# Numerators of a linear attention, from one block matmul per head pair to two matmuls per pair on 64 rows of the array each

## The chip, the cores and the metric

The kernel runs on one core of a Trainium2 chip. The metric is the device time of one execution in microseconds (us), as the median of several runs. TensorE does the matmuls, VectorE (DVE) and ScalarE (ACT) the elementwise work and the reads of PSUM, GpSimd (POOL) some subtractions, and SyncE (SP) issues most DMAs. PSUM has eight banks of 512 fp32 columns in 128 partitions.

## The reference

One layer on 625 rows of 1,024 features: a layer norm, then a graph attention (four heads) and a linear attention (sixteen heads) side by side, added to the input, then a second layer norm and a product with ternary weights. The change touches the linear attention alone:

```python
q = jax.nn.elu(q) + 1.0
k = jax.nn.elu(k) + 1.0
kv = jnp.einsum('bnhd,bnhf->bhdf', k, v)
k_sum = k.sum(axis=1)
numerator = jnp.einsum('bnhd,bhdf->bnhf', q, kv)
denominator = jnp.einsum('bnhd,bhd->bnh', q, k_sum)[..., None] + 1e-06
attn = (numerator / denominator).reshape(b, s, dm)
return attn @ w_o
```

There are 16 heads of 64 features, so 8 pairs of heads. Per head, `kv` is 64 x 64 and `k_sum` 64 x 1; the kernel holds them together as 64 x 65.

## The kernel before

The 625 rows are five tiles of P = 125 rows (`t` from 0 to 4). All large products are made in three passes of fp32r (`three_pass`, L1246 to L1248) for accuracy; the numerators are plain fp32 matmuls, and each of those leaves two load records and two matmul records in a trace.

The order of work on every engine is written out by hand; engines wait for one another on counting semaphores. On TensorE the part around the change runs as follows.

1. `kv` (L1422): for each half of the heads, 80 small matmuls. The first head of a pair is written to PSUM partitions 0 to 63 and the second to 64 to 127, each on 64 columns of the array. This happens twice, once in each turn of a loop over `j`.
2. DVE copies the results to `kv_blocks` (L1056, L1057), with the two heads of a pair on the diagonal of a 128 x 130 block: columns 0 to 63 and 128 are the first head's, 64 to 127 and 129 the second's, and the rest is zero (GpSimd clears it, L358).
3. The q projection: 16 units of weights (`i`), two for each pair `r`. Its results become `q_t` (DVE and ACT, signalled by `q_ready`), features in partitions, a pair of heads per 128 partitions.
4. `numerator(t, b)` (L1427): tile t, chunk b of the pairs (three, three and two pairs, `PB`), one matmul for each pair: `q_t` of the tile is loaded as the 128 x 125 stationary operand, and the 130 columns of the pair's block are moved through. Chunk b goes to PSUM bank 7 - b. The first tile's chunks stand behind units 8 and 12 of the q projection and in the first product; those of the other tiles follow one another.
5. `attention(t, parts)` on DVE (L1072): for each chunk an addition of epsilon to the denominators, a reciprocal, and two multiplications (one per head of the pairs) into `rows`.
6. `attn_transposes(t, b)` on TensorE (L1443) turns `rows` into banks 4 and 5, ACT (L585) makes `act_hi` of it and DVE `act_lo` (`attn_split`, L1101, signalled by `attn_lo`).
7. `product(t, ...)` (L1481): the product with `w_o` in three passes. The numerators and transposes of the next tile stand between the products of this one.

Behind all five products come the second layer norm's last statistics, the quantisation and the ternary product (L1559).

Of the kernel before, what the change touches and what calls it, by code (L numbers as in the profile page):

```python
# [5 lines left out]
def gps_layer(nc, x, edges, a_lr, weights, ffn_weights, bias, out):  # L6
# [11 lines left out]
    ds = bass.ds  # L18
# [48 lines left out]
    with ctx:  # L67
# [61 lines left out]
        tern = at("tern", [128, KT, D], fp8, TERN)  # L129
        kv_blocks = at("kv_blocks", [128, NPAIR, PAIR + 2], f32, KVO)  # L130
        counts = at("counts", [P, NT, N], i16, CNT)
# [123 lines left out]

        PB = [3, 3, 2]
        def parts_of(t):
# [80 lines left out]
        def _(pool):  # L338
# [17 lines left out]
            for s in range(QUAD):  # L356
                lo_unit(s, s)
            pool.memset(kv_blocks[:], 0.0).then_inc(kv_zero, 1)  # L358
            pool.wait_ge(w_lo_z, ZU)
# [282 lines left out]
        def _(dve):  # L642
# [373 lines left out]
            for j in range(2):  # L1016
                dve.wait_ge(up, 1)
                dve.wait_ge(el_free, j * 2 + 2)
                scores(0, j)
                scores(1, j)  # L1020
                probs(0, j)
                late = [(nt, a) for nt in range(NT) for a in range(2)]
                if j == 0:
                    dve.wait_ge(alr_late_in, 2 * 16)
                else:
                    for nt in range(NT):
                        z_low(1, nt)
                for u in range(UPS):
                    if u == PHI_UNIT:
                        for nt in range(NT):  # L1030
                            phi_min(j, nt)
                    take(u, j)
                    if u + 2 < UPS:
                        scores(u + 2, j)
                    if u + 1 < UPS:
                        probs(u + 1, j)
                    if PHI_UNIT <= u < PHI_UNIT + NT:
                        phi_end(j, u - PHI_UNIT)
                    elif j == 0:
                        nt, a = late.pop(0)  # L1040
                        z_dots(1, nt, [a])
                    add_gat(u, j)

                if j == 0:
                    for nt, a in late:
                        z_dots(1, nt, [a])
                    dve.wait_ge(el, Z_CH * NT * ELS + 1)
                    diagonals(1)
                for b in range(2):
                    dve.wait_ge(kv_done, j * 2 + (b + 2))  # L1050
                    dve.wait_ge(kv_zero, 1)
# [19 lines left out]

            def attention(t, parts):  # L1072

                for b in parts:
                    dve.wait_ge(num_done, 3 * t + b + 1)
                    src, dv = num_of(b), den_of(t, b)
                    dve.tensor_scalar(dv, src[:, :, PAIR:PAIR + 2], DEN_EPS, None, ALU.add).then_inc(at_den, 1)
                for b in parts:
                    dve.wait_ge(at_den, 3 * t + b + 1)
                    dve.reciprocal(den_of(t, b), den_of(t, b)).then_inc(at_rec, 1)  # L1080
                for b in parts:
                    dve.wait_ge(at_rec, 3 * t + b + 1)
                    if t >= 2 and b == 0:
                        dve.wait_ge(attn_t, 2 * (t - 1))
                    src, dv, n = num_of(b), den_of(t, b), PB[b]
                    dst = rows[:, t % 2, 3 * b * PAIR:(3 * b + n) * PAIR].rearrange("p (r f) -> p r f", f=PAIR)
                    for h in range(2):
                        dve.tensor_tensor(dst[:, :, h * DK:(h + 1) * DK], src[:, :, h * DK:(h + 1) * DK],
                                          dv[:, :, h:h + 1].broadcast_to([P, n, DK]), ALU.mult).then_inc(attn_ready, 1)

            def num_of(b):
                return ps[:P, 7 - b, :PB[b] * (PAIR + 2)].rearrange("p (r f) -> p r f", f=PAIR + 2)

            def den_of(t, b):
                return den[:, t % 2, 6 * b:6 * b + 2 * PB[b]].rearrange("p (r h) -> p r h", h=2)

# [12 lines left out]
            for r in range(NPAIR):  # L1109
# [3 lines left out]
                if r == 4:  # L1113
                    attention(0, [0])
                elif r == 6:
                    attention(0, [1])
                for h, (_, kept) in enumerate(HALVES):
# [65 lines left out]

            attention(0, [2])
            attn_split(0, 1)
            for t in range(NT):
                if t + 1 < NT:
                    attention(t + 1, range(3))
# [54 lines left out]
        def _(pe):  # L1243
# [133 lines left out]
            with pe.Fori(0, 2) as j:  # L1377
                for g in range(2 * KT):
# [10 lines left out]
                    if g == EL_STEP:  # L1389
                        pe.wait_ge(count_out, 8)  # L1390

                        for a in range(2):
                            pe.wait_ge(diag_ready, j * 2 + (a + 1))
                            if a == 0:
                                pe.wait_ge(kv_free, j * 8 + 1)
                            else:
# [29 lines left out]

            def numerator(t, b):  # L1427

                if t > 0 and b < 2:
                    pe.wait_ge(attn_ready, 6 * t)  # L1430
                elif t > 0:
                    pe.wait_ge(attn_lo, 2 * t)
                for r in range(3 * b, 3 * b + PB[b]):
                    if t == 0:
                        pe.wait_ge(q_ready, 2 * r + 1)
                    elif t == 1 and r == 0:
                        pe.wait_ge(q_ready, 2 * NPAIR)
                    i = r - 3 * b
                    last = pe.matmul(ps[:P, 7 - b, i * (PAIR + 2):(i + 1) * (PAIR + 2)],  # L1439
                                     q_t[:, r, t * P:(t + 1) * P], kv_blocks[:, r, :], start=True, stop=True)  # L1440
                last.then_inc(num_done, 1)

            def attn_transposes(t, b):  # L1443
                pe.wait_ge(attn_ready, 6 * t + 4 + 2 * b)
                if t > 0:
# [7 lines left out]
            for i in range(NU):  # L1453
# [16 lines left out]
                if i == 8:  # L1470
                    pe.wait_ge(kv_free, 2 * 8 + 1)
                    pe.wait_ge(agg_free, NUNIT + 1)
# [34 lines left out]
            product(0, 1, 2, H)  # L1507
            numerator(1, 0)
            numerator(1, 1)
            numerator(1, 2)  # L1510
            product(0, 0, H, KT)
# [4 lines left out]
            for t in range(1, NT):  # L1516
                if t + 1 < NT:
                    for b in range(3):
                        numerator(t + 1, b)
                product(t, 0, 0, KT)  # L1520
# [107 lines left out]
```

## Time and profile before

| | |
|---|---|
| median of 3 runs | 423.76 us (423.61 to 423.92) |
| the profiled execution's own time | 422.14 us |
| its span, first to last instruction | 420.3 us |
| TensorE busy | 401.2 us (95%) |
| DVE, ACT, POOL busy | 328.0, 180.2, 107.0 us |
| mean granted clock of TensorE | 1.000 of full speed |

Busy time of an engine is the union of its instructions' times; a matmul's end is modelled, and matmuls overlap, so the distance from start to start is what one costs in a stream. The profiled execution took 1.84 us more than its span, and 1.62 us less than the median of the runs.

### The profile page before, as it was taken

What the parts mean: (1) busy time and instruction counts of PE and PEld (TensorE: products, weight loads), DVE (VectorE), ACT (ScalarE), POOL (GpSimd) and SP (SyncE); (2) the same over time, 40 slices, a digit from 0 to 9 for tenths busy, and PEclk for the clock granted to TensorE, in tenths of its full rate; (3) what the DMA queues carried; (4) which work ended last, traced back from release to release, by engine and by line L of the source; (5) the groups of instructions that cost most, each with busy time, mean ns of one, the idle gap of its engine ahead of it and who ended that gap; (6) DMA issues with size and microseconds to landing.
All of it is one profiled execution on the core that took longest, in us unless ns stands there. A gap on an engine that the chain in (4) does not pass through costs nothing.

```text
span 420.3 us, 7315 instructions
## 1 busy us (share of the span) xinstructions
PE 401.2 (95%) x2478; PEld 344.4 (82%) x2478; DVE 328.0 (78%) x876; ACT 180.2 (43%) x315; POOL 107.0 (25%) x96
## 2 busy tenths in 40 slices
PE   2599999999999999999999999999999999999996
PEld 1477778898888788888888888999999888888864
DVE  7989999979859799765977997166979467667695
ACT  2665464226446554533366544343443122212441
POOL 4500000000422222213322222285795002220230
PEclk9999999999999999999999999999999999999999
DMA  7924662311122111111221101346765200000026
GB/s 211 278 94 131 195 173 83 101 51 38 51 75 53 50 50 29 49 51 50 75 50 51 42 33 50 123 113 216 218 186 176 73 2 0 2 0 0 2 60 186
DMA packets 19747, 36.47 MB, mean 87 GB/s; under 512 B 2632, under 2 KB 3132, under 8 KB 19718
## 3 DMA queue, kind: packets, MB, share of 16 engines
q1 hardware_dynamic: 17442, 32.05, 26.3%
q10 hardware_dynamic: 2276, 4.05, 3.4%
q8 instruction: 16, 0.26, 0.3%
q14 instruction: 13, 0.11, 0.1%
HBM read 33.54 MB, written 2.56 MB: 86 GB/s over the span
## 4 chain that ended last, share of the span: by engine, by line
PE 83%; DVE 9%; ACT 3%; DMA 3%; issue 1%; ACTq 0%; SPq 0%; DVEq 0%
PE ps L1246 22%; PE ps L1247 22%; PE ps L1248 22%; PE ps L1559 4%; DMA f_raw<-in_ffn_weights 3%; PE ps L1385 2%; PE ps L1364 2%; PE ps L1439 2%; DVE bn L805 1%; PE ps L1422 1%; PE ps L1400 1%; PE ps L1448 1%; ACT w_hi L398 1%; DVE k_sb L956 1%; ACT f_raw L423 1%
## 5 line engine op out<-in xcount | busy, mean ns | idle before, releaser
L353 POOL TENSOR_TENSOR w_lo<-w_raw,w_hi 128x512 fp32r<-128x512 f32 x36 | 48.1, 1340 | 214.1 <-ACT w_hi L398 124.0
L1246 PE MATMUL ps<-w_hi,act_hi 128*125 128x512 f32 x240 | 97.6, 407 | 1.1 <-ACT counts L501 0.7
L1247 PE MATMUL ps<-w_lo,act_hi 128*125 128x512 f32 x240 | 94.9, 396 | 0.0
L1248 PE MATMUL ps<-w_hi,act_lo 128*125 128x512 f32 x240 | 94.7, 395 | 0.0
L398 ACT ACTIVATE w_hi<-w_raw 128x512 fp32r<-128x512 f32 x52 | 32.5, 631 | 55.5 <-PE ps L1248 54.2
L1246 PEld LDWEIGHTS ps<-w_hi,act_hi 128*125 128x125 f32 x240 | 44.8, 187 | 11.2 <-issue 1.3
L1248 PEld LDWEIGHTS ps<-w_hi,act_lo 128*125 128x125 f32 x240 | 44.6, 186 | 11.4
L1247 PEld LDWEIGHTS ps<-w_lo,act_hi 128*125 128x125 f32 x240 | 44.7, 186 | 9.5
L1246 PE MATMUL ps<-act_hi,w_hi 128*128 128x312 f32 (+1 forms) x128 | 39.7, 310 | 0.0
L1247 PE MATMUL ps<-act_lo,w_hi 128*128 128x312 f32 (+1 forms) x128 | 39.1, 306 | 0.0
L1248 PE MATMUL ps<-act_hi,w_lo 128*128 128x312 f32 (+1 forms) x128 | 39.1, 306 | 0.0
L1246 PE MATMUL ps<-wo_hi,act_hi 128*125 128x512 f32 (+1 forms) x88 | 33.7, 383 | 0.0
L1247 PE MATMUL ps<-wo_lo,act_hi 128*125 128x512 f32 (+1 forms) x88 | 33.0, 375 | 0.0
L1248 PE MATMUL ps<-wo_hi,act_lo 128*125 128x512 f32 (+1 forms) x88 | 32.9, 374 | 0.0
L391 POOL TENSOR_TENSOR x_sb<-x_sb,bias_sb 125x256 f32<-125x256 f32 x20 | 14.6, 763 | 66.1 <-ACT normed L609 56.0
L1000 DVE TENSOR_TENSOR pt_lo<-ps,pt_hi 125x625 fp32r<-125x625 f32 x20 | 16.2, 810 | 15.5 <-ACT pt_hi L544 15.5
L1246 PE MATMUL ps<-z_parts,pt_hi 125*125 x100 | 28.1, 281 | 0.0
L1247 PE MATMUL ps<-z_parts,pt_hi 125*125 x100 | 28.0, 280 | 0.0
L1248 PE MATMUL ps<-z_parts,pt_lo 125*125 x100 | 28.0, 280 | 0.0
L375 POOL TENSOR_TENSOR wo_lo<-w_raw,wo_hi 128x512 fp32r<-128x512 f32 x16 | 23.7, 1486 | 12.0 <-ACT wo_hi L565 12.0
L544 ACT ACTIVATE pt_hi<-ps 125x625 fp32r<-125x625 f32 x20 | 13.9, 694 | 28.6 <-PE ps L1385 28.6
L1247 PEld LDWEIGHTS ps<-act_lo,w_hi 128*128 128x128 f32 x128 | 24.3, 190 | 0.0
(202 smaller groups left out, 836.2 us busy)
## 6 DMA issues: line engine op xcount, KB each, us to landing
w_raw<-in_weights SPq DMA_DIRECT2D x80, 256.0 KB, 2.8
f_raw<-in_ffn_weights SPq DMA_DIRECT2D x18, 256.0 KB, 3.4
f_raw<-in_ffn_weights ACTq DMA_DIRECT2D x14, 256.0 KB, 2.9
x_sb<-in_x SPq DMA_DIRECT2D x5, 448.0 KB
out<-x_sb SPq DMA_DIRECT2D x9, 224.0 KB
alr_first<-in_a_lr SPq DMA_DIRECT2D x1, 448.0 KB
bias_sb<-in_bias SPq DMA_DIRECT2D x1, 448.0 KB
x_sb<-in_x SPq DMA_DIRECT2D x5, 52.0 KB
```

The costliest lines, as they stand in the source:

```text
L353: pool.tensor_tensor(w_lo[:, s, :], w_raw[:, s, :], w_hi[:, s, :].bitcast(f32), ALU.subtract).then_inc(w_ready, 1)
L375: pool.tensor_tensor(wo_lo[:, k, c * CH:(c + 1) * CH], w_raw[:, stream_o(i) % QUAD, :], wo_hi[:, k, c * CH:(c + 1) * CH].bitcast(f32), ALU ...
L391: pool.tensor_tensor(x_sb[:, t, sl], x_sb[:, t, sl], bias_sb[:, sl], ALU.add).then_inc(biased, 1)
L398: act.activation(w_hi[:, slot, :], w_raw[:, slot, :], ACT.Copy).then_inc(w_hi_ready, 1)
L544: act.activation(pt_hi[:], pt_ps[:P, 0:NT, :P], ACT.Copy).then_inc(pt_hi_ready, 1)
L1000: dve.tensor_tensor(pt_lo[:], pt_ps[:P, 0:NT, :P], pt_hi[:].bitcast(f32), ALU.subtract).then_inc(pt_ready, 1)
L1246: pe.matmul(dst, a[0], b[0], start=first, stop=False)
L1247: pe.matmul(dst, a[0], b[1], start=False, stop=False)
L1248: return pe.matmul(dst, a[1], b[0], start=False, stop=last)
L1364: last = pe.matmul(flat[:, ds(unit_at[u], SPART)], onehot_d[slot][:, g, :, t], onehot_s[slot][:, g, :, t], start=False, stop=False)
L1385: last = pe.transpose(pt_ps[:P, s, :P], prob[:, u % 2, s * P:(s + 1) * P], ident[:P, :P])
L1559: last = pe.matmul(ps[:P, part_bank(t, i), :hi - lo], quant_t[:, t % 2, k, :P], tern[:, k, lo:hi], start=k == 0, stop=k == KT - 1)
```

## The change

Before, a pair of heads is one matmul with 128 rows of weights. After, seven of the eight pairs are two matmuls each. The first head's uses partitions 0 to 63 of `q_t` as its stationary operand, that is rows 0 to 63 of the array, and writes its 65 columns to bank 7; the second head's uses rows 64 to 127 and writes to bank 6. Seven times 65 columns fit in a bank and eight do not, so the eighth pair stays a block of 128 rows and 130 columns (`kv_last`) and writes to bank 5. DVE now copies `kv` as it lies in PSUM (`kv_heads`), one copy where there were four, and two more copies fill the eighth pair's block. From the second tile on a tile's numerators are one chunk with one signal: TensorE waits once ahead of it for all three banks, and DVE reads a whole tile with three additions, one reciprocal and three multiplications. The first tile keeps its three chunks.

```diff
-        kv_blocks = at("kv_blocks", [128, NPAIR, PAIR + 2], f32, KVO)
+        kv_heads = at("kv_heads", [128, NPAIR, DK + 1], f32, KVO)
+        kv_last = at("kv_last", [128, 2 * (DK + 1)], f32, KVO + 2112)
...
-        PB = [3, 3, 2]
+        CHUNKS = [(0, 3), (3, 6), (6, NPAIR)]
+        IN_BANK = CH // (DK + 1)
+
+        def chunk_of(t, b):
+            return CHUNKS[b] if t == 0 else (0, NPAIR)
+
+        def chunks(t):
+            return 0 if t == 0 else len(CHUNKS) - 1 + t
+
+        def attn_ops(t):
+            return 0 if t == 0 else 2 * len(CHUNKS) + 1 + 3 * (t - 1)
...
-            pool.memset(kv_blocks[:], 0.0).then_inc(kv_zero, 1)
+            pool.memset(kv_last[:], 0.0).then_inc(kv_zero, 1)
...
-                    dve.wait_ge(kv_zero, 1)
-                    for h in range(2):
-                        rws = slice(h * DK, (h + 1) * DK)
-                        src = ps[rws, 5 + b, :2 * (DK + 1)].rearrange("p (r f) -> p r f", f=DK + 1)
-                        dst = kv_blocks[rws, ds(j * HP + 2 * b, 2), :]
-                        dve.tensor_copy(dst[:, :, h * DK:(h + 1) * DK], src[:, :, :DK]).then_inc(kv_free, 1)
-                        dve.tensor_copy(dst[:, :, PAIR + h:PAIR + h + 1], src[:, :, DK:DK + 1]).then_inc(kv_free, 1)
+                    dve.tensor_copy(kv_heads[:, ds(j * HP + 2 * b, 2), :],
+                                    ps[:, 5 + b, :2 * (DK + 1)].rearrange("p (r f) -> p r f", f=DK + 1)).then_inc(kv_free, 1)
+                    if j * HP + 2 * b + 2 == NPAIR:
+                        dve.wait_ge(kv_zero, 1)
+                        for h in range(2):
+                            rws = slice(h * DK, (h + 1) * DK)
+                            dve.tensor_copy(kv_last[rws, h * (DK + 1):(h + 1) * (DK + 1)],
+                                            ps[rws, 5 + b, DK + 1:2 * (DK + 1)]).then_inc(kv_free, 1)
...
+            def attention(t, b=0):
+
+                r0, r1 = chunk_of(t, b)
+                held = den[:, t % 2, :].rearrange("p (r h) -> p r h", h=2)
+                dst = rows[:, t % 2, :].rearrange("p (r h f) -> p r h f", h=2, f=DK)
+                pieces = []
+                for h in range(2):
+                    n = min(r1, IN_BANK) - r0
+                    src = ps[:P, 7 - h, r0 * (DK + 1):(r0 + n) * (DK + 1)].rearrange("p (r f) -> p r f", f=DK + 1)
+                    pieces.append((src, held[:, r0:r0 + n, h:h + 1], dst[:, r0:r0 + n, h, :], n))
+                if r1 > IN_BANK:
+                    src = ps[:P, 5, :2 * (DK + 1)].rearrange("p (h f) -> p h f", f=DK + 1)
+                    pieces.append((src, held[:, IN_BANK, :].rearrange("p (h o) -> p h o", o=1), dst[:, IN_BANK, :, :], 2))
+
+                dve.wait_ge(num_done, chunks(t) + b + 1)
+                for src, dv, _, _ in pieces:
+                    dve.tensor_scalar(dv, src[:, :, DK:DK + 1], DEN_EPS, None, ALU.add).then_inc(at_den, 1)
+                dve.wait_ge(at_den, attn_ops(t) + 2 * b + len(pieces))
+                dve.reciprocal(held[:, r0:r1, :], held[:, r0:r1, :]).then_inc(at_rec, 1)
+                dve.wait_ge(at_rec, chunks(t) + b + 1)
+                if t >= 2:
+                    dve.wait_ge(attn_t, 2 * (t - 1))
+                for src, dv, to, n in pieces:
+                    dve.tensor_tensor(to, src[:, :, :DK], dv.broadcast_to([P, n, DK]), ALU.mult).then_inc(attn_ready, 1)
...
-            def numerator(t, b):
-
-                if t > 0 and b < 2:
-                    pe.wait_ge(attn_ready, 6 * t)
-                elif t > 0:
+            def numerator(t, b=0):
+
+                def head(r, h):
+                    return pe.matmul(ps[:P, 7 - h, r * (DK + 1):(r + 1) * (DK + 1)], q_t[h * DK:(h + 1) * DK, r, t * P:(t + 1) * P],
+                                     kv_heads[h * DK:(h + 1) * DK, r, :], start=True, stop=True)
+
+                r0, r1 = chunk_of(t, b)
+                if t > 0:
+                    pe.wait_ge(attn_ready, attn_ops(t))
                     pe.wait_ge(attn_lo, 2 * t)
...
+                if t == 0:
+                    pe.wait_ge(q_ready, 2 * (r1 - 1) + 1)
+                elif t == 1:
+                    pe.wait_ge(q_ready, 2 * NPAIR)
+                for r in range(r0, min(r1, IN_BANK)):
+                    head(r, 0)
+                    last = head(r, 1)
+                if r1 > IN_BANK:
+                    last = pe.matmul(ps[:P, 5, :2 * (DK + 1)], q_t[:, IN_BANK, t * P:(t + 1) * P], kv_last[:],
+                                     start=True, stop=True)
                 last.then_inc(num_done, 1)
```

The rows that follow are program rows (line, operation, output and inputs, size, semaphores waited for). Lines after the change are 13 to 15 higher, so L1259 to L1261 are the three passes that were L1246 to L1248. First TensorE, between the products of the second tile: the numerators of the third tile, before,

```order
L1248 MATMUL ps<-wo_hi,act_lo 125x512
L1439 MATMUL ps<-kv_blocks,q_t 125x130 [waits attn_ready]
L1439 MATMUL ps<-kv_blocks,q_t 125x130 x2
L1439 MATMUL ps<-kv_blocks,q_t 125x130 [waits attn_ready]
L1439 MATMUL ps<-kv_blocks,q_t 125x130 x2
L1439 MATMUL ps<-kv_blocks,q_t 125x130 [waits attn_lo]
L1439 MATMUL ps<-kv_blocks,q_t 125x130
L1246 MATMUL ps<-wo_hi,act_hi 125x512 [waits q_ready,attn_lo]
```

and after:

```order
L1261 MATMUL ps<-wo_hi,act_lo 125x512
L1443 MATMUL ps<-kv_heads,q_t 125x65 [waits attn_lo,attn_ready]
L1443 MATMUL ps<-kv_heads,q_t 125x65 x13
L1458 MATMUL ps<-kv_last,q_t 125x130
L1259 MATMUL ps<-wo_hi,act_hi 125x512 [waits q_ready,attn_lo]
```

Eight matmuls of 130 columns became fourteen of 65 and one of 130, and the wait for `attn_lo`, which stood ahead of the seventh pair, stands ahead of the first.

Next TensorE in the first tile's last chunk, inside the first product, after the change (before, this was two rows of L1439 that wait for `q_ready`):

```order
L1261 MATMUL ps<-wo_hi,act_lo 125x512
L1443 MATMUL ps<-kv_heads,q_t 125x65 [waits q_ready]
L1443 MATMUL ps<-kv_heads,q_t 125x65
L1458 MATMUL ps<-kv_last,q_t 125x130
L1259 MATMUL ps<-wo_hi,act_hi 125x512 [waits w_ready]
```

Here the matmuls on 64 rows come and go for a single pair; the first tile's other two chunks have six such matmuls each, with full-height matmuls on both sides.

Last DVE, the third tile's normalisation, before,

```order
L1077 TENSOR_SCALAR den<-ps 125x6 [waits num_done] x2
L1077 TENSOR_SCALAR den<-ps 125x4 [waits num_done]
L1080 RECIPROCAL den<-den 125x6 [waits at_den] x2
L1080 RECIPROCAL den<-den 125x4 [waits at_den]
L1088 TENSOR_TENSOR rows<-ps,den 125x3x64 [waits attn_t,at_rec]
L1088 TENSOR_TENSOR rows<-ps,den 125x3x64
L1088 TENSOR_TENSOR rows<-ps,den 125x3x64 [waits at_rec]
L1088 TENSOR_TENSOR rows<-ps,den 125x3x64
L1088 TENSOR_TENSOR rows<-ps,den 125x2x64 [waits at_rec]
L1088 TENSOR_TENSOR rows<-ps,den 125x2x64
```

and after:

```order
L1101 TENSOR_SCALAR den<-ps 125x7 [waits num_done]
L1101 TENSOR_SCALAR den<-ps 125x7
L1101 TENSOR_SCALAR den<-ps 125x2
L1103 RECIPROCAL den<-den 125x16 [waits at_den]
L1108 TENSOR_TENSOR rows<-ps,den 125x7x64 [waits attn_t,at_rec]
L1108 TENSOR_TENSOR rows<-ps,den 125x7x64
L1108 TENSOR_TENSOR rows<-ps,den 125x128
```

Twelve instructions became seven; they cover the same columns.

## Rows read from the trace of the kernel before

**Rows 1.** Busy time, share and instructions of each engine, whole span.

```profile
PE 401.2 (95%) x2478; PEld 344.4 (82%) x2478; DVE 328.0 (78%) x876; ACT 180.2 (43%) x315; POOL 107.0 (25%) x96
```

**Rows 2.** TensorE's waits: line, releaser, us in total, times, longest.

```profile
PE ps L1385 <- DVE ssum L992: 1.2, 2, 0.8
```

**Rows 3.** Chain that ended last, from 299 us on: start, us, what.

```profile
by line: PE ps L1246 28.8%; PE ps L1248 28.7%; PE ps L1247 28.7%; PE ps L1439 9.5%; PE ps L1448 4.6%
...
299.92 0.67 PE ps L1439 x6
...
332.30 1.78 PE ps L1439 x16
...
393.36 0.42 DVE x_sb L1142
```

**Rows 4.** Numerators (L1439) and kv (L1422) by line: count, ns min/median/max.

```profile
L1439 PE MATMUL ps<-kv_blocks,q_t x80: 272/273/277, 299.8 to 369.8; 128*125 128x130 f32 x80
...
L1422 PE MATMUL ps<-v_sb,k_sb x160: 220/222/271, 181.6 to 268.4; 125*64 125x65 f32 x160
```

**Rows 5.** Timeline of kv (L1422) and its neighbours: start, us, engine, line, count.

```profile
181.78 1.91 PE L1422 MATMUL ps<-v_sb,k_sb 125*64 125x65 f32 x59
...
265.86 0.28 PE L1248 MATMUL ps<-z_parts,pt_lo 125*125 x1
266.07 0.34 PE L1422 MATMUL ps<-v_sb,k_sb 125*64 125x65 f32 x4
...
268.55 0.19 PEld L1246 LDWEIGHTS ps<-act_hi,w_hi 128*128 128x128 f32 x1
268.66 0.19 PEld L1247 LDWEIGHTS ps<-act_lo,w_hi 128*128 128x128 f32 x1
...
268.80 0.31 PE L1247 MATMUL ps<-act_lo,w_hi 128*128 128x312 f32 x1
268.95 0.30 PE L1248 MATMUL ps<-act_hi,w_lo 128*128 128x312 f32 x1
```

**Rows 6.** Timeline where fp32 weights of 128 columns serve a short matmul.

```profile
82.31 0.43 PEld L1346 LDWEIGHTS ps<-abs_sum,ones 128*128 128x128 f32 x2
82.66 0.19 PEld L1246 LDWEIGHTS ps<-w_hi,act_hi 128*125 128x125 f32 x1
...
82.55 0.28 PE L1346 MATMUL ps<-abs_sum,ones 128*128 128x1 f32 x2
...
396.39 0.30 PEld L1545 LDWEIGHTS ps<-ident,amax 125*128 125x128 f32 x2 [0.52 <-DVE amax L1180]
```

**Rows 7.** Timeline: ends of attn_split (L1101) and the numerators behind them.

```profile
331.57 0.68 DVE L1101 TENSOR_TENSOR act_lo<-ps,act_hi 128x500 fp32r<-128x500 f32 x1 [2.94 <-ACT act_hi L585]
...
331.91 0.39 PE L1248 MATMUL ps<-wo_hi,act_lo 128*125 128x512 f32 x1
...
332.13 0.38 PE L1439 MATMUL ps<-kv_blocks,q_t 128*125 128x130 f32 x2
...
339.37 1.27 DVE L1101 TENSOR_TENSOR act_lo<-ps,act_hi 128x500 fp32r<-128x500 f32 x2 [3.41 <-ACT act_hi L585]
...
340.13 0.39 PE L1248 MATMUL ps<-wo_hi,act_lo 128*125 128x512 f32 x1
...
352.37 0.67 DVE L1101 TENSOR_TENSOR act_lo<-ps,act_hi 128x500 fp32r<-128x500 f32 x1
...
354.20 0.38 PE L1439 MATMUL ps<-kv_blocks,q_t 128*125 128x130 f32 x2
```

**Rows 8.** Timeline of DVE: the operation that releases the load at 396.39.

```profile
396.12 0.22 DVE L1180 SCALAR_TENSOR_TENSOR amax<-ln,amax 125x1 f32<-125x1 f32 x1
```

**Rows 9.** Timeline: third tile's multiplications, and the transposes that need them.

```profile
347.76 1.54 DVE L1088 TENSOR_TENSOR rows<-ps,den 125x192 f32<-125x192 f32 x6
...
350.30 0.37 PEld L1448 LDWEIGHTS ps<-ident,rows 125*128 125x128 f32 x2
```

**Rows 10.** Timeline of DVE behind the kv copies of the first turn.

```profile
194.96 0.15 DVE L970 TENSOR_SCALAR sm<-elr 125x1 f32<-125x1 f32 x1 [4.40 <-ACT el_rows L537]
```

More of the change, by code:

```diff
@@ L1070, in ternary @@
                                          saturate=False).then_inc(f_tern, 1)
[L1072 to L1095, printed above, removed]
+            def attention(t, b=0):
[20 more added lines that the diff above has]
+                    dve.tensor_tensor(to, src[:, :, :DK], dv.broadcast_to([P, n, DK]), ALU.mult).then_inc(attn_ready, 1)
@@ L1113, in _ @@
                 if r == 4:
-                    attention(0, [0])
+                    attention(0, 0)
                 elif r == 6:
-                    attention(0, [1])
+                    attention(0, 1)
                 for h, (_, kept) in enumerate(HALVES):
@@ L1182, in second_ln @@
                 dve.tensor_scalar(c[:, 9:10], c[:, 7:8], c[:, 6:7], None, ALU.mult).then_inc(ln_b, 1)
-            attention(0, [2])
+            attention(0, 2)
             attn_split(0, 1)
@@ L1187, in _ @@
                 if t + 1 < NT:
-                    attention(t + 1, range(3))
+                    attention(t + 1)
                     attn_split(t + 1, 0)
@@ L1394, in _ @@
                             if a == 0:
-                                pe.wait_ge(kv_free, j * 8 + 1)
+                                pe.wait_ge(kv_free, j * 2 + 1)
                             else:
@@ L1425, in _ @@
                     last.then_inc(kv_done, 1)
-            def numerator(t, b):
-                if t > 0 and b < 2:
-                    pe.wait_ge(attn_ready, 6 * t)
-                elif t > 0:
-                    pe.wait_ge(attn_lo, 2 * t)
[L1433 to L1440, printed above, removed]
+            def numerator(t, b=0):
[5 more added lines that the diff above has]
+                    pe.wait_ge(attn_ready, attn_ops(t))
+                    pe.wait_ge(attn_lo, 2 * t)
+                if t == 0:
[8 more added lines that the diff above has]
+                                     start=True, stop=True)
                 last.then_inc(num_done, 1)
             def attn_transposes(t, b):
-                pe.wait_ge(attn_ready, 6 * t + 4 + 2 * b)
+                pe.wait_ge(attn_ready, attn_ops(t) + (4 if t == 0 else 2) if b == 0 else attn_ops(t + 1))
                 if t > 0:
@@ L1470, in _ @@
                 if i == 8:
-                    pe.wait_ge(kv_free, 2 * 8 + 1)
+                    pe.wait_ge(kv_free, 2 * 2 + 2 + 1)
                     pe.wait_ge(agg_free, NUNIT + 1)
@@ L1507, in _ @@
             product(0, 1, 2, H)
-            numerator(1, 0)
-            numerator(1, 1)
-            numerator(1, 2)
+            numerator(1)
             product(0, 0, H, KT)
@@ L1517, in _ @@
                 if t + 1 < NT:
-                    for b in range(3):
-                        numerator(t + 1, b)
+                    numerator(t + 1)
                 product(t, 0, 0, KT)
```

## The prediction

> **What bounds the kernel now.** I read the busy times first: TensorE is busy for 401.2 of 420.3 us, DVE for 328.0 [rows 1]. Then TensorE's waits, for that share is a mean over stages: once the products run, the longest one listed is 1.2 us in two pieces, for the softmax of the graph attention [rows 2]. Then the chain of waits from 299 us on: it is TensorE alone until 393.36, where DVE's last statistics take over, and the numerators are 9.5% of that stretch [rows 3]. So in the stretch of the change a nanosecond that TensorE gains or loses is one that the kernel gains or loses, and one that DVE gains there is worth nothing as long as the product behind it is not waiting.
>
> **What a numerator costs now.** 16 records of one tile take 1.78 us in the chain, six records of a first-tile chunk 0.67 [rows 3], so 0.111 us for a record, two records for a matmul, and 80 records in five tiles [rows 4] make 8.9 us.
>
> **Removed and added on TensorE: the stream.** Where two matmuls sit on different parts of the array, this trace has an example: kv puts the two heads of a pair on different 64 columns. 59 of its records start within 1.91 - 0.22 = 1.69 us (the last one's own 0.22 is its median duration [rows 4]), which is 29 steps from pair to pair, 0.058 us a step [rows 5]. A step is two records, one of each head. Those two do run side by side, since one after the other at the numerators' 0.111 for 130 columns, halved for 65, would take 0.111.
>
> It is tempting to price the new pairs at 0.058 as well. The difference is the stationary operand: 64 columns there, 125 here. What loading costs when the matmul is short shows at L1346, whose matmul has one column. Its two loads start from 82.31 and the second ends at 82.74, with 0.19 for a load (as the one behind it), so it began at 82.55, and the next load starts at 82.66 [rows 6]: 0.11 us from load to load, with next to no columns to move. The two loads of L1545 tell the same: 0.30 for two of 0.19, so 0.11 apart [rows 6]. A fp32 load of 128 columns thus holds its part of the array for 0.11 us, and the numerators' 0.111 a record is at both limits, that of moving 130 columns and that of loading 125. Halving the moved columns leaves the load.
>
> No row shows a load of 125 columns on 64 rows of the array. Its bounds for a pair of records (one of each head): 0.058, if half the rows load in half the time or less; 0.11, if the height makes no difference and both halves load side by side; 0.22, if the two loads queue behind one another. I take 0.11: the loads of kv's two heads, on different columns, overlap like their matmuls, and all rows have the same 0.11 at any number of moved columns. Then a tile has 14 steps of pairs (7 pairs of heads, two records a head) at 0.11 and two records of the eighth pair's block at 0.111: 1.76 us for 1.78. The stream gains nothing.
>
> **Added on TensorE: going in and out of the split array.** Around kv, the last full matmul starts at 265.86 and would give way after 0.12; the first kv matmul is at 266.07, so 0.09 late, and its own load is then uncovered, 0.06 (a load of 64 columns has at most the 0.058 of a step). At the end the load of the next full matmul starts at 268.55, and the load behind it at 268.66. The whole passage: from 265.86 to 268.80, 2.94 us, less 0.12 for the full matmul, less 40 steps of 0.058 (2.33), less 0.15 for the first full matmul behind (268.95 - 268.80), leaves 0.34 [rows 5]. That is a price of splitting the array and joining it again: twice 0.09 of emptying, 0.06 and 0.11 of uncovered loads.
>
> Before, the numerators pass without any of this, being full matmuls like their neighbours. After, each chunk goes in and out once: three chunks of the first tile and four whole tiles, 7 times. The price here by the same parts: 0.09 + 0.11 in, 0.09 + 0.11 out, less the 0.05 of its step that the last head's matmul does not need: 0.35, and 7 x 0.35 = 2.45 us. Its bounds are 0, if a split by rows costs nothing, and these 2.45. I take 2.45, since kv is the nearest row. The Trainium skill ("TensorEngine Tiling (Array Packing)", Key Properties) says that changing the tiling mode, and not merely the tile, drains the engine, which no row of a split by rows here shows; without the rule and without kv's price the term would be 0.
>
> **Moved on TensorE: the wait for `attn_lo`.** It now stands ahead of a tile's first numerator, in the order of TensorE; behind it wait all numerators of the tile, DVE's normalisation and the next product. In the second tile DVE's split ends at 331.57 + 0.68 = 332.25, in the third at 339.37 + 1.27 = 340.64 [rows 7]. From the end of a DVE operation to the load it releases is 0.05 (396.34 to 396.39) [rows 6, 8], so 332.30 and 340.69. Emptied, the array would be ready for that load 0.23 + 0.09 behind the starts of the last products, 331.91 and 340.13 (0.23 being 332.13 less 331.91, rounded up), at 332.23 and 340.45 [rows 7]. The waits cost 0.07 and 0.24, 0.31 together. In the fourth tile the split ends at 353.04, 1.2 us ahead of the numerators at 354.20 [rows 7]: no wait, and the fifth has the same order. With no emptying, the matmul could start at 332.13 as now and waits until 332.41 with its load; in the third tile it would be 340.36 and waits until 340.80: 0.28 + 0.44 = 0.72.
>
> **DVE and GpSimd.** In a tile, twelve instructions become seven over the same columns, but begin only when the last numerator is done. The transposes of the third tile are loaded at 350.30, and the multiplications end at 347.76 + 1.54 = 349.30 [rows 9]: 1.0 us of cover there, and if that cover were gone, TensorE would wait by what is missing. Fewer instructions do not need more. The copies of kv, eight of them in a turn, become two or four. In the first turn DVE sits idle for 4.40 us behind them, for ACT's rows which wait for TensorE [rows 10]; in the second TensorE has left kv by 268.55 and reads them from 299.92 on [rows 3, 5]. Nothing comes of either, nor of the shorter memset.
>
> **The sum.** Stream 0 (-0.1 to +7.7 and, faster, -3.6), in and out 2.45 (0 to 2.45), waits 0.31: +2.75 us, so 424.9 for the profiled execution's 422.14. The median of the runs is 1.62 above that execution, so 426.5 us. That likeliest case by itself lies between 425.6 and 427.3.
>
> **The rivals.**
> *The split costs, the load does not bind (faster).* A pair's step is 0.058 as in kv. Saved: 5 x 14 x (0.111 - 0.058) = 3.7; paid: 7 x 0.35 (0.06 for a load in the place of 0.11, but nothing of the last step is spare) and 0.31. Result -0.9, 422.8. For it: kv's step. Against it: L1346's 0.11.
> *The same without a price for going in and out (faster).* -3.7, plus waits of about 0.6: 420.6. This is the case on the other side: the mechanism is the array's two halves working at once, its place the seven pairs, and it decides from the point where a step falls under 0.111 - 2.75/70 = 0.072 if the passages are paid. The Trainium skill ("TensorEngine Tiling (Array Packing)", Theoretical Speedup) gives up to 2x where a dimension is at most 64. By that rule alone the seven pairs would take half their time, which is this case's saving within 0.2 us. Against it in the trace, again, is the load; the skill ("TensorE: Matmul & The Clock Gate", LDWEIGHTS) lets a load's time go by its columns and not by its rows, so that 64 rows would load no faster.
> *No price for going in and out, load binds (same).* Only the waits are left: +0.7, 424.5.
> *The two loads queue (much slower).* +0.11 in each of 70 steps, 7.7, and 0.11 more in each of 7 entries, 0.8: with the 2.75 it is +11.2, 435.0; without passages 432. Kv's overlapping loads speak against it, but they lie on different columns, where these lie on the same columns and different rows.
>
> **How the numbers follow.** The forecast has 52%, the load-bound case with free passages 17%, the faster ones 10% (with passages) and 9% (without), queueing loads 12%. The range of 422.0 to 429.0 leaves out the last two, 21%, of which a partial queueing (up to a third of 7.7 us on top of the forecast) comes back inside it. A measurement of this kernel tells about 0.2%, 0.85 us, from no change. Faster by more: 9%, and of the 10% at -0.9 about two thirds, 0.16. Same: 17% and the rest of that case, 0.20. Slower: 0.64.
>
> **What would show it.** In the profile after: the starts of pairs of head records (6 to 10 ns apart, if side by side) 0.11 us from pair to pair, 0.058 for the first rivals, 0.22 for queueing loads; a gap of about 0.2 between the last product's end and the first head's matmul's effective start, and another ahead of the block; whole tiles at 2.1 us, where they took 1.78, and the second and third tile longer by their waits, which would be listed for `act_lo` (L1114). I am wrong if the loads of 64 rows are quicker than those of 128, or if the two halves take turns.

## The result, and the profile after

The changed kernel takes 425.05 us in the median of 9 runs (424.17 to 425.77), the kernel before 423.74 in 9 runs on the same chip: 1.3 us more by the medians. Over all these runs the ratio is 1.0038, with a 95% interval from 1.0022 to 1.0054, or 0.9 to 2.3 us more. Repeated later on 12 runs it is 1.0056 (1.0039 to 1.0073). It is slower by a few tenths of a per cent, which is the forecast's direction and somewhat less than its size.

The profiled execution took 425.13 us with a span of 423.3. First the busy times, which answer to [rows 1], from the page of the kernel after:

```profile
PE 403.9 (95%) x2548; PEld 344.8 (81%) x2548; DVE 326.9 (77%) x851; ACT 180.2 (43%) x315; POOL 106.0 (25%) x96
```

TensorE has 70 records more (140 of heads and 10 of the eighth pair's block where 80 stood) and is busy for 2.7 us longer. DVE and GpSimd have each lost about 1 us, and the kernel has become longer all the same. TensorE's waits of the kernel after (line, releaser, us in total, times, longest) show the long one of [rows 2], and below it one that was not there before:

```profile
PE ps L1398 <- DVE ssum L1004: 1.2, 2, 0.9
PE ps L1443 <- DVE act_lo L1114: 0.3, 1, 0.3
```

The instructions of the numerators' line L1443, by count, ns min/median/max, and first and last start, answer to [rows 4]:

```profile
L1443 PEld LDWEIGHTS ps<-kv_heads,q_t x140: 180/186/186, 300.3 to 372.4; 64*125 64x125 f32 x140
L1443 PE MATMUL ps<-kv_heads,q_t x140: 269/269/319, 300.3 to 372.5; 64*125 64x65 f32 x140
```

Of a record's duration nothing is to be read but that its end is modelled: it is 269 ns for 65 columns and was 273 for 130. What a record costs is seen from the starts. Here is the timeline around the fourth tile's numerators in the kernel after (start, us, engine, line, count; the two PE rows of L1443 come from a wide and a narrow window):

```profile
356.54 0.40 PE L1261 MATMUL ps<-wo_hi,act_lo 128*125 128x512 f32 x1
356.86 1.74 PE L1443 MATMUL ps<-kv_heads,q_t 64*125 64x65 f32 x28
...
357.02 1.48 PE L1443 MATMUL ps<-kv_heads,q_t 64*125 64x65 f32 x24
...
358.54 0.49 PE L1458 MATMUL ps<-kv_last,q_t 128*125 128x130 f32 x2
358.78 0.47 PE L1259 MATMUL ps<-wo_hi,act_hi 128*125 128x512 f32 x1
359.09 0.39 PE L1260 MATMUL ps<-wo_lo,act_hi 128*125 128x512 f32 x1
```

The 24 records are 12 pairs whose two records start 7 ns apart, so there are 11 steps in 1.48 - 0.27 - 0.007 us: 0.109 from pair to pair. The halves of the array do work at once, and a pair of half-height records costs what one full-height record cost. Going in, the first head stands 0.32 behind the last product's start, where full products follow one another at 0.23, and the first step of the heads is 0.16 (356.86 to 357.02) where the others are 0.109: 0.09 + 0.05. Going out, the last head starts at 356.86 + 1.74 - 0.27 = 358.33, the two records of the block at 358.54 and 358.54 + 0.49 - 0.27 = 358.76: about 0.21 from each to the next, where full records follow one another at 0.11, so 0.10 + 0.10. The 0.31 from the first product behind the numerators to the second is no part of the price, since the kernel before has it too. The same place in the timeline of the kernel before:

```profile
353.97 0.39 PE L1248 MATMUL ps<-wo_hi,act_lo 128*125 128x512 f32 x1
354.20 1.94 PE L1439 MATMUL ps<-kv_blocks,q_t 128*125 128x130 f32 x16
355.89 0.47 PE L1246 MATMUL ps<-wo_hi,act_hi 128*125 128x512 f32 x1
356.21 0.40 PE L1247 MATMUL ps<-wo_lo,act_hi 128*125 128x512 f32 x1
```

From the last product ahead to the second one behind it is 2.24 us before and 2.55 after. I call this stretch a **passage** and measure it the same way in every kernel, since no modelled end comes into it. There are seven, three chunks of the first tile and four whole tiles (us, each the difference of two starts in a timeline; the sums were taken before rounding):

| kernel | chunk 1 | chunk 2 | chunk 3 | tile 2 | tile 3 | tile 4 | tile 5 | sum |
|---|---|---|---|---|---|---|---|---|
| before | 0.95 | 0.96 | 0.91 | 2.25 | 2.24 | 2.24 | 2.24 | 11.80 |
| after | 1.28 | 1.28 | 1.25 | 2.68 | 2.89 | 2.56 | 2.56 | 14.50 |

Each has grown by 0.32 to 0.34, and tile 2 and tile 3 by a further 0.12 and 0.33. Together that is +2.70 us. The span grew by 3.0: 0.5 lies ahead of the first passage (its product starts at 300.11 for 299.62), which the change does not touch, 2.70 in the passages, and what is left is -0.2. Half of that is in the products between the fourth and the fifth tile's numerators, from 356.21 to 367.89 before, 11.68, and from 359.09 to 370.68 after, 11.59. The repeats show it again, so this 0.1 is the change's, a small gain; its cause stays open. The other tenth lies behind the last passage, where two executions of one program differ by as much. The chain of waits of the kernel after, from 299 us on, answers to [rows 3] (start, us, what; L1467 has the transposes that were at L1448):

```profile
by line: PE ps L1259 27.8%; PE ps L1261 27.4%; PE ps L1260 27.3%; PE ps L1443 9.2%; PE ps L1467 4.0%; PE ps L1458 2.2%; DVE act_lo L1114 1.2%; ACT act_hi L597 0.6%; issue 0.3%
...
300.42 0.80 PE ps L1443 x12
...
333.85 1.74 PE ps L1443 x28
335.59 0.42 PE ps L1458 x2
...
341.31 0.51 DVE act_lo L1114
...
342.72 1.74 PE ps L1443 x28
```

Where the chain held only TensorE in this stretch, it now goes through DVE's `act_lo` at 341.31, the split that the third tile's numerators wait for. The heads alone fill the 1.74 us that eight pairs took in 1.78, and the block's 0.42 comes on top: it holds the two records of the eighth pair and the way out of the split array.

### The profile page after: what moved, and what is told of

Read it like the earlier page. It is cut to its first block, busy times and chain, and to the rows that moved or that the text cites. A ratio compares the mean times of both kernels' runs of the same rounds, so it can differ in the third digit from the quotient of the medians.

```text
span 423.3 us, 7427 instructions
## 1 busy us (share of the span) xinstructions
PE 403.9 (95%) x2548; PEld 344.8 (81%) x2548; DVE 326.9 (77%) x851; ACT 180.2 (43%) x315; POOL 106.0 (25%) x96
## 3 DMA queue, kind: packets, MB, share of 16 engines
HBM read 33.54 MB, written 2.56 MB: 85 GB/s over the span
## 4 chain that ended last, share of the span: by engine, by line
PE 82%; DVE 9%; ACT 4%; DMA 3%; issue 1%; ACTq 0%; SPq 0%; DVEq 0%
PE ps L1259 22%; PE ps L1260 22%; PE ps L1261 22%; PE ps L1575 4%; DMA f_raw<-in_ffn_weights 3%; PE ps L1398 2%; PE ps L1377 2%; PE ps L1443 2%; DVE bn L817 1%; PE ps L1435 1%; PE ps L1413 1%; PE ps L1467 1%; ACT w_hi L410 1%; ACT f_raw L435 1%; DVE k_sb L968 1%
## 5 line engine op out<-in xcount | busy, mean ns | idle before, releaser
L1259 PE MATMUL ps<-w_hi,act_hi 128*125 128x512 f32 x240 | 97.8, 408 | 1.1 <-ACT counts L513 0.7
L1261 PE MATMUL ps<-w_hi,act_lo 128*125 128x512 f32 x240 | 94.8, 395 | 0.0
L1261 PEld LDWEIGHTS ps<-w_hi,act_lo 128*125 128x125 f32 x240 | 44.8, 186 | 11.5
L1259 PEld LDWEIGHTS ps<-w_hi,act_hi 128*125 128x125 f32 x240 | 44.8, 187 | 11.3 <-issue 1.3
L1259 PE MATMUL ps<-act_hi,w_hi 128*128 128x312 f32 (+1 forms) x128 | 39.7, 310 | 0.0
L1261 PE MATMUL ps<-act_hi,w_lo 128*128 128x312 f32 (+1 forms) x128 | 39.1, 306 | 0.0
L1259 PE MATMUL ps<-wo_hi,act_hi 128*125 128x512 f32 (+1 forms) x88 | 33.7, 383 | 0.0
L1261 PE MATMUL ps<-wo_hi,act_lo 128*125 128x512 f32 (+1 forms) x88 | 32.9, 374 | 0.0
L1259 PE MATMUL ps<-z_parts,pt_hi 125*125 x100 | 28.1, 281 | 0.0
L1261 PE MATMUL ps<-z_parts,pt_lo 125*125 x100 | 28.0, 280 | 0.0
L1259 PEld LDWEIGHTS ps<-act_hi,w_hi 128*128 128x128 f32 x128 | 24.1, 189 | 0.2
```

The costliest lines, as they stand in the source:

```text
L1259: pe.matmul(dst, a[0], b[0], start=first, stop=False)
L1261: return pe.matmul(dst, a[1], b[0], start=False, stop=last)
```

## The experiments

The theory to be tested: the stream gains nothing because loading 125 columns takes 0.11 us at any height; each passage through the split array costs about a third of a microsecond; the wait that was moved ahead costs some tenths in tiles 2 and 3. Against it stand: that the halves hinder each other, or moving the columns binds, and not the load; that the longer time is the wait's alone, or something else's. Passages of all experiments, as above:

| kernel | chunk 1 | chunk 2 | chunk 3 | tile 2 | tile 3 | tile 4 | tile 5 | sum |
|---|---|---|---|---|---|---|---|---|
| both again: before | 0.95 | 0.96 | 0.91 | 2.25 | 2.24 | 2.24 | 2.24 | 11.79 |
| both again: after | 1.28 | 1.28 | 1.25 | 2.68 | 2.88 | 2.56 | 2.56 | 14.48 |
| columns loaded 96 | 1.14 | 1.14 | 1.20 | 2.34 | 2.55 | 2.22 | 2.22 | 12.81 |
| columns moved 33 | 1.26 | 1.26 | 1.23 | 2.65 | 2.85 | 2.53 | 2.53 | 14.30 |
| block in the middle | 1.28 | 1.28 | 1.25 | 3.02 | 3.23 | 2.90 | 2.90 | 15.87 |
| heads apart | 1.55 | 1.55 | 1.25 | 3.79 | 4.01 | 3.70 | 3.70 | 19.54 |
| wait later | 1.28 | 1.28 | 1.25 | 2.56 | 2.56 | 2.56 | 2.56 | 14.04 |
| wait earlier, else before | 0.95 | 0.96 | 0.91 | 2.53 | 2.75 | 2.24 | 2.24 | 12.58 |

**Does the load bind? 96 columns loaded.** The changed kernel with 96 of a tile's 125 rows for the heads, so that the attention of the other rows is left out (the line of the loads; DVE's normalisation is cut to the same 96):

```diff
...
-    return pe.matmul(ps[:P, 7 - h, ...], q_t[h * DK:(h + 1) * DK, r, t * P:(t + 1) * P],
+    return pe.matmul(ps[:96, 7 - h, ...], q_t[h * DK:(h + 1) * DK, r, t * P:t * P + 96],
...
```

> The changed kernel with 96 of a tile's 125 rows in the heads' matmuls (fewer columns of weights to load, the same 65 columns to move) and DVE's normalisation on 96 partitions; it leaves out the attention of the last 29 rows of each tile for seven of eight pairs. Theory, that the load sets the step: 0.109 x 96/125 = 0.084 us a step, 0.35 us off a whole tile's passage, 1.7 us off the kernel. Rival, that the step is an interval of TensorE's own or of moving the columns: 0.109 as before.

Measured: 423.77 us, 1.0007 of before (0.9989 to 1.0025). Its timeline in the fourth tile, from a wide and a narrower window:

```profile
355.65 1.41 PE L1444 MATMUL ps<-kv_heads,q_t 64*96 64x65 f32 x28
...
355.96 0.85 PE L1444 MATMUL ps<-kv_heads,q_t 64*96 64x65 f32 x16
```

A record is 0.245 here by its line's median, so 16 of them hold 7 steps in 0.85 - 0.245 - 0.006: 0.085 from pair to pair, which is 0.109 x 96/125 = 0.084. Whole tiles are 0.335 shorter than in the kernel after, 13 steps of 0.025 = 0.33. The moved columns are the same 65. The loaded columns set the step.

**Does moving bind? 33 columns moved.** The changed kernel with half of each head's features (and the column of the denominator, which becomes a feature's; the output's columns and DVE's normalisation are cut to match):

```diff
...
-                     kv_heads[h * DK:(h + 1) * DK, r, :], start=True, stop=True)
+                     kv_heads[h * DK:(h + 1) * DK, r, :33], start=True, stop=True)
...
```

> The changed kernel with 33 of 65 columns moved per head and all 125 columns of weights loaded; it leaves out half of the features of seven pairs, and DVE normalises half of them, by another column than the denominator. Theory, that the load sets the step: 0.109 us as before, passages shorter by at most the last matmul's 0.03. Rival, that moving sets it: about 0.055 to 0.06 us a step, 0.7 us off a whole tile.

Measured: 425.20 us, 1.0059 of before (1.004 to 1.0077). Its timeline in the fourth tile:

```profile
356.74 1.72 PE L1443 MATMUL ps<-kv_heads,q_t 64*125 64x33 f32 x28
...
356.87 1.59 PE L1443 MATMUL ps<-kv_heads,q_t 64*125 64x33 f32 x26
```

Twelve steps lie in 1.59 - 0.27 - 0.007 us, 0.109 again, with half the columns to move. Only the first step of a passage is 0.03 shorter. The rival that moving binds is out, and so is any gain from moving fewer columns here. It also settles a doubt about the 96 loaded columns, which shrink what is written to PSUM as well: here what the heads write is halved, and the step stays.

**What does one passage cost? The block in the middle.** The changed kernel, with the eighth pair's full-height block issued between the fourth and the fifth pair of heads, so that a tile leaves the split array and enters it once more (`block` is that matmul, in a function of its own):

```diff
...
 for r in range(r0, min(r1, IN_BANK)):
+    if t > 0 and r == 4:
+        block()
     head(r, 0)
     last = head(r, 1)
-if r1 > IN_BANK:
+if t == 0 and r1 > IN_BANK:
...
```

> The changed kernel with the eighth pair's block between the fourth and the fifth pair of the tiles two to five, so that each of these tiles goes into the split array twice and not once, with the same matmuls. Theory, that going in and out costs by the passage: +0.33 us in each of four tiles, passages of 2.56 become 2.89, +1.3 us in all, about 0.3% on top of the changed kernel's ratio. Rival, that the extra belongs to the head matmuls themselves (a slower pair step, a slow first pair per chunk only where products precede): passages unchanged within 0.1 us.

Measured: 426.5 us, 1.0076 of before (1.005 to 1.0103). Its timeline in the fourth tile:

```profile
357.72 1.09 PE L1443 MATMUL ps<-kv_heads,q_t 64*125 64x65 f32 x16
358.74 0.49 PE L1455 MATMUL ps<-kv_last,q_t 128*125 128x130 f32 x2
359.16 0.87 PE L1443 MATMUL ps<-kv_heads,q_t 64*125 64x65 f32 x12
```

The work is the same and in the same amount, yet each of the four tiles is 0.34 longer (3.02 for 2.68, 3.23 for 2.89, 2.90 for 2.56 twice). This is the price by itself, and it is that of kv's split by columns, 0.34 [rows 5]. It is not the change of PSUM bank that comes with the block: the numerators of the kernel before change bank twice in a tile and start (1.94 - 0.27)/15 = 0.111 apart all the same. The Trainium skill ("TensorEngine Tiling (Array Packing)", Key Properties) says that a change of mode drains the engine; it gives no price, and the traces agree with it at 0.32 to 0.34 us for a way in and out.

**Do the halves need each other as neighbours? Heads apart.** All first heads of a chunk, then all second heads:

```diff
...
     head(r, 0)
+for r in range(r0, min(r1, IN_BANK)):
     last = head(r, 1)
...
```

> The changed kernel with all first heads of a chunk ahead of all second heads, so that no two neighbours lie on different rows, except where the order changes over. Theory, that two loads on different rows run side by side and one part of the array takes 0.109 us a record: 28 records in single file instead of 14 steps, +1.5 us in a whole tile and +7.4 us over all five, ratio about 1.022. Rival, that TensorE reaches past its neighbours to the other rows' matmuls: no change; if only the loads were reached for, in between.

Measured: 432.86 us, 1.025 of before (1.0186 to 1.0315). That is the middle of four runs, of which two took 429.74 and 430.51 us at a granted clock of 1.000 and two 435.21 and 435.5 at 0.987; the trace is that of the first. Three pieces of the fourth tile's timeline, the whole and two moments in it:

```profile
359.19 2.88 PE L1443 MATMUL ps<-kv_heads,q_t 64*125 64x65 f32 x28
...
359.57 0.49 PE L1443 MATMUL ps<-kv_heads,q_t 64*125 64x65 f32 x3
...
360.50 0.43 PE L1443 MATMUL ps<-kv_heads,q_t 64*125 64x65 f32 x4
```

At 359.57 the records start (0.49 - 0.27)/2 = 0.11 apart: one half works alone. At 360.50 they start (0.43 - 0.27)/3 = 0.053 apart: both work. Whole tiles are 1.11 to 1.14 longer than in the kernel after, not the 14 x 0.109 = 1.53 of two streams one after the other; the missing 0.39 is 3.6 records. A chunk of six records a half is 0.27 longer for 6 x 0.109 = 0.65, so 0.39 again. (Chunk 3 has a single pair, whose order the edit leaves as it was.) So the theory's number was too high, and the rival's, nothing, was wrong: in chunks of either length the two halves overlapped by three to four records, and no more. The pairs of the change are well within it.

**What does the moved wait cost? Taken later, and put into the kernel before.** In the changed kernel the wait for `attn_lo` stands ahead of the block, in place of ahead of the first head:

```diff
...
     pe.wait_ge(attn_ready, attn_ops(t))
-    pe.wait_ge(attn_lo, 2 * t)
 ...
 if r1 > IN_BANK:
+    if t > 0:
+        pe.wait_ge(attn_lo, 2 * t)
...
```

> The changed kernel with the wait for act_lo moved from the first head to the block of the eighth pair, the only one of the tile that writes where the transposes' results lie. Theory: the second and third tile's passages fall from 2.68 and 2.89 to the 2.56 of the fourth and fifth (0.12 and 0.33 us), in sum -0.45 us or -0.1%, and no other passage changes. Rival, that the extra in these tiles comes from something else than that wait (banks, DVE reading): the passages stay at 2.68 and 2.89.

Measured: 425.41 us, 1.0051 of before (1.0033 to 1.007). All four tiles take 2.56 us; -0.46 in the sum, which the runs cannot tell from the changed kernel's time, but the trace can. The other way, the kernel before takes both waits at a tile's first numerator:

```diff
...
-if t > 0 and b < 2:
+if t > 0 and b == 0:
     pe.wait_ge(attn_ready, 6 * t)
-elif t > 0:
     pe.wait_ge(attn_lo, 2 * t)
...
```

> The kernel before, with full-height matmuls, where the wait for act_lo alone is moved ahead of a tile's first numerator as in the change. Theory: nothing is drained here, so the wait shows in full, as it was worked out for free passages: second tile +0.28, third +0.44 us over the 2.24, fourth and fifth unchanged, +0.7 us in sum or +0.17%. Rival, that the wait is hidden in TensorE's queue: all four tiles at 2.24 us and no change.

Measured: 424.23 us, 1.0013 of before (0.999 to 1.0036), which the runs cannot tell from no change; the trace can, with tiles 2 and 3 longer by 0.29 and 0.50. The timeline of the third tile in the changed kernel, the split on DVE, the last product, and the heads' loads (PEld) and matmuls:

```profile
341.31 1.26 DVE L1114 TENSOR_TENSOR act_lo<-ps,act_hi 128x500 fp32r<-128x500 f32 x2 [3.29 <-ACT act_hi L597]
...
342.06 0.40 PE L1261 MATMUL ps<-wo_hi,act_lo 128*125 128x512 f32 x1
...
342.69 0.65 PEld L1443 LDWEIGHTS ps<-kv_heads,q_t 64*125 64x125 f32 x10 [0.67 <-issue]
342.72 1.74 PE L1443 MATMUL ps<-kv_heads,q_t 64*125 64x65 f32 x28 [0.27 <-DVE act_lo L1114]
```

The same place where the wait stands later:

```profile
341.73 0.40 PE L1261 MATMUL ps<-wo_hi,act_lo 128*125 128x512 f32 x1
342.05 1.74 PE L1443 MATMUL ps<-kv_heads,q_t 64*125 64x65 f32 x28
```

And in the kernel before with the wait earlier:

```profile
341.95 0.40 PE L1248 MATMUL ps<-wo_hi,act_lo 128*125 128x512 f32 x1
342.62 2.02 PE L1438 MATMUL ps<-kv_blocks,q_t 128*125 128x130 f32 x16 [0.27 <-DVE act_lo L1101]
```

With the wait first, the heads start 0.66 behind the product, 0.34 later than the 0.32 of the kernel whose wait stands further back. In the kernel before, the same wait alone makes it 0.67, where full matmuls follow at 0.23. So part of the wait is hidden by the emptying of the array, as the forecast had it: 0.12 and 0.33 in the split array, 0.29 and 0.50 without. A wait at that place is a plain loss, but taking it away brings back only 0.46 of 2.70 us.

**Both kernels again.** The time had grown by less than the trace: 0.9 to 2.3 us, against 2.70. Either something else in the change gives back about 1 us, or executions of one program differ by that much among themselves. Both were run again, twelve times each, and profiled.

> The kernel before, unchanged, as a control of what one and the same program does from execution to execution. If the 1.1 us that the passages of the changed kernel cost more in its trace (2.7) than in its median (1.6) are the start's variation alone, this kernel's first numerator starts up to 1 us later or earlier than the 299.76 of the first profile, by matmuls that wait for the first weights at about 25 us, and its passages (from the last full matmul ahead of a chunk to the second one behind it) are again 0.95, 0.96, 0.91 and four times 2.24 us. If the change gives something back elsewhere, this kernel's first numerator starts within 0.2 us of 299.76.

> The changed kernel, unchanged, beside the kernel before on the same chip. Passages again 1.28, 1.28, 1.25, 2.68, 2.89, 2.56 and 2.56 us, 2.70 us more than before in sum. By the theory that these alone decide, the ratio is 1.0055 to 1.0065; by the rival that something else of the change gives back a microsecond, 1.003 to 1.004 again.

Measured: before 423.55 us, 1.0004 of before (0.9987 to 1.0021); after 425.66, 1.0056 (1.0039 to 1.0073). The passages are those of the first pair to 0.02. But the first numerator of this profile of the kernel before starts at 302.67 where it was 299.76 in the first one, and its span is 423.1 for 420.3: 2.9 us, and the program is the same. By 28.68 us the repeat is 2.7 behind. The timeline of the repeated kernel before, ACT's and TensorE's rows:

```profile
16.35 0.63 ACT L398 ACTIVATE w_hi<-w_raw 128x512 fp32r<-128x512 f32 x1 [0.56 <-DMA w_raw<-in_weights]
17.91 0.63 ACT L398 ACTIVATE w_hi<-w_raw 128x512 fp32r<-128x512 f32 x1 [0.93 <-DMA w_raw<-in_weights]
19.82 1.93 PE L1262 MATMUL ps<-ident,rows 125*128 125x125 f32 x8 [4.29 <-ACT rows L405]
...
27.40 0.63 PE L1247 MATMUL ps<-w_lo,act_hi 128*125 128x512 f32 x1
...
28.68 0.40 PE L1247 MATMUL ps<-w_lo,act_hi 128*125 128x512 f32 x1
```

and in the first profile of the same program, in the same order:

```profile
14.47 2.18 ACT L398 ACTIVATE w_hi<-w_raw 128x512 fp32r<-128x512 f32 x4
18.09 1.93 PE L1262 MATMUL ps<-ident,rows 125*128 125x125 f32 x8 [2.57 <-ACT rows L405]
...
25.29 0.39 PE L1247 MATMUL ps<-w_lo,act_hi 128*125 128x512 f32 x1
...
25.98 0.40 PE L1247 MATMUL ps<-w_lo,act_hi 128*125 128x512 f32 x1
```

ACT waits for two transfers there that had landed in time in the other execution, and TensorE's transposes come 1.7 us later. The rest has another source. The first products behind a wait start 0.43 apart, later ones 0.23, at a granted clock that is listed as 1.00 throughout, and it differs how long the slow ones last: the three steps from 27.40 to 28.68 are 0.43 each in the repeat, and the same three, from 25.29 to 25.98, are 0.23 in the first profile. In the profile of the repeated kernel after, the first numerator is at 300.84, so that by spans alone the change would have cost 423.9 - 423.1 = 0.8 us; but the first passage begins 1.9 earlier here (300.60 for 302.53), and without that it is 2.7, of which 2.69 in the passages and next to nothing elsewhere. So the rival that the change gives back 1 us is not borne out by the traces. The 2.70 us, 0.64% of 423.7, lies inside the repeat's interval and just above the end of the first one, 0.54%. In five of the six experiments, all but heads apart, the sum of the passages less that of before (2.24 for the later wait, 0.79 for the earlier one, 1.02 for 96 loaded columns, 2.50 for 33 moved, 4.07 for the block) lies inside the interval of the ratio. What made the first measurement that much smaller, beside the scatter of the start, stays open.

## Why the prediction was right

The forecast was 426.5 us, with the chance on slower; 425.05 and 425.66 were measured, inside the range.

*The stream gains nothing*: right, and by the reason given. A step of a pair took 0.109 where 0.11 was forecast, with bounds of 0.058 and 0.22. The experiments with 96 loaded and 33 moved columns showed that it is the load. That kv has 0.058 is no contradiction: it loads 64 columns, and 0.109 x 64/125 is 0.056. That the 0.111 of a numerator before was also the limit of moving 130 columns, as the prediction has it, no run shows; the load alone accounts for it. The rivals that priced the pairs by kv fell at this point, and with 0.109 in place of 0.22 the queueing loads too. A whole tile takes 1.74 + 0.42 = 2.16 us in the chain; 2.1 was forecast.

*Seven times in and out, 0.35 each, 2.45*: right in the mechanism and within 0.01 in the price. The block in the middle gives 0.34, and so do the parts in the fourth tile, 0.09 + 0.05 in and 0.10 + 0.10 out, though the forecast had divided them otherwise. In the kernel whose wait stands further back, the seven passages are 14.04 - 11.80 = 2.24 longer, 0.32 each, as the stream gave a little back: 14 x 0.109 + 2 x 0.11 = 1.75 for 16 x 0.111 = 1.78 in a whole tile, which the forecast had seen (1.76 for 1.78) and put at nothing. The case of free passages fell here.

*The wait that is moved, 0.07 and 0.24*: right in place and kind, too low in size: 0.12 and 0.33. The forecast took 0.05 from the end of a DVE operation to the load that it releases [rows 6, 8]. Here the split ends at 341.31 + 1.26 = 342.57 and the load starts at 342.69, 0.12, and the first head 0.03 behind its load, which without the wait start together (the fourth tile). Tile 2 has 0.07 and 0.03 by the same rows:

```profile
333.06 0.68 DVE L1114 TENSOR_TENSOR act_lo<-ps,act_hi 128x500 fp32r<-128x500 f32 x1 [2.74 <-ACT act_hi L597]
...
333.81 0.33 PEld L1443 LDWEIGHTS ps<-kv_heads,q_t 64*125 64x125 f32 x4 [0.46 <-issue]
333.85 0.40 PE L1443 MATMUL ps<-kv_heads,q_t 64*125 64x65 f32 x3
```

These parts make up the difference of 0.14.

*Nothing from DVE and GpSimd*: right within what the runs can tell. Outside the start and the passages the span changed by -0.2 us in one pair of profiles and by 0.0 in the other. The third tile's multiplications end at 349.90 + 1.35 = 351.25, and its transposes load at 352.87, so the cover of 1.0 us [rows 9] has even grown to 1.6:

```profile
349.90 1.35 DVE L1108 TENSOR_TENSOR rows<-ps,den 125x448 f32<-125x448 f32 x3
...
352.87 1.01 PEld L1467 LDWEIGHTS ps<-ident,rows 125*128 125x128 f32 x8
```

*The sum*: +2.75 forecast, +2.70 in the passages of the first pair of traces and 2.69 in the second. The number was in the end the median of before, 423.76, and this sum. It came out 1.5 us too high (0.8 in the repeat), since the medians differ by 1.3 and 2.1 us, and by the ratios by 1.6 and 2.4. No term of the sum is off by more than 0.2 us, and that their errors nearly cancel is luck; what failed, if anything, is the step from the trace to the median. Its scatter, up to 2.9 us in the start alone, is larger than the effect, and more runs than these would be needed to say whether 0.3 us are given back somewhere.

## What to carry to other kernels

Two half-height matmuls on the two halves of the array, in the place of a full-height one that holds zeros, halve the columns that are moved and not those that are loaded. So look first at what loading the stationary operand takes (here 0.109 us for 125 columns in fp32 at 64 rows, 0.11 at 128 [rows 6]): if the old matmul was already at that limit, splitting gains nothing, as here. That it gains where moving sets the step is argued, as no run here has such a case. Then each stretch of split matmuls between full ones costs a way in and out (here 0.32 to 0.34 us), so it should be long, or stand beside other split work (not tried here). And where one profile's time is set against a median, compare fixed pairs of starts inside the trace, since the start of the program alone moved the span here by more than the change.

## What the runs showed of the hardware that was not expected

With the heads apart, the two halves ran at once over some 3.5 records that were not neighbours in the program. Each half has 14 records, the first step 0.16 and the others 0.109. The last one starts at 359.19 + 2.88 - 0.27 = 361.80, so the second half began at about 361.80 - 12 x 0.109 - 0.16 = 360.33. The first half has its fourth record at 359.57, so its fourteenth would be at 359.57 + 10 x 0.109 = 360.66. A matmul of the second half thus seems to start beside the first half's eleventh record and ahead of three that stand before it. The Trainium skill ("TensorE: Matmul & The Clock Gate", Step-by-step: what each phase is for) says that only loads are pulled ahead and matmuls stay in program order; by that the second half would begin no sooner than the fourteenth record of the first, 0.33 later than it did. The records do not say which half they belong to, so the order itself is a reading; what is measured is that the tile grew by 1.14 and not by 1.53.

The start of one and the same program, up to the first numerator, took 299.76 and 302.67 us in two executions, and the fp32r products behind its first waits started 0.43 us apart before they went over to 0.23, at a listed granted clock of 1.00.
